# A fused convolution's first tiles: all seeds by VectorE, late x tails and late logits moved back, one head by ScalarE

## The diff under test

VectorE now makes the seed of tile 0 as well, from products of half the lanes; `whole`, `op_neg` and its sign column are gone. The two late tails on VectorE stand behind the halving of tile 0 instead of ahead of round 0. TensorE's later logits stand behind `first_points` of tile 3 instead of ahead of it, and the early ones between the last terms of tiles 0 and 1. The head of point 1 is made by ScalarE; VectorE's early tails, weight tails and coupler tails are reordered. One warm-up matmul fewer.

```diff
-WARM_MORE = 4
+WARM_MORE = 3
-SEEDED = 1
-NEG_COLS = (K - 1) * PW + SEEDED * P
@@ TensorE, first_sums
                 def piece(i, term, rows):
-                    if i < SEEDED:
-                        whole(op[0][:, :, 0, :], i, banks(i)[0], True, term, rows)
-                    else:
-                        *_, last = shared(0, 0, i, banks(i), True, term, rows)
+                    *_, last = shared(0, 0, i, banks(i), True, term, rows)
...
-                logits(0, True)
                 pe.wait_ge(w_tails[0], K)
-                for term in range(2):
-                    piece(2, term, range(K))
-                for i in range(SEEDED, 3):
+                for i in range(3):
+                    if i == 1:
+                        logits(0, True)
+                    if i == 2:
+                        for term in range(2):
+                            piece(2, term, range(K))
                     *_, upper, lower = shared(0, 0, i, banks(i), True, 2)
-                    upper.then_inc(m1_done, SEEDED + 1 if i == SEEDED else 1)
-                    lower.then_inc(m2_done, SEEDED + 1 if i == SEEDED else 1)
-                for i in range(SEEDED):
-                    whole(op[0][:, :, 0, :], i, banks(i)[0], True, 2)
-                pe.wait_ge(negated, 1)
-                for i in range(SEEDED):
-                    for term in range(len(TERMS)):
-                        whole(op_neg, i, banks(i)[1], True, term)
+                    upper.then_inc(m1_done, 1)
+                    lower.then_inc(m2_done, 1)
@@ TensorE, last_points and round_
-                if not begin or i >= SEEDED:
-                    pe.wait_ge(seeded, n * 2 * TILES + 2 * i + 2 + 2 * LOOK)
+                pe.wait_ge(seeded, n * 2 * TILES + 2 * i + 2 + 2 * LOOK)
...
                     last_points(i, n, begin)
-                    if begin and i == 1:
-                        logits(0)
                     if i < TILES - 2 and not (begin and i == 0):
                         first_points(i + 2, n, begin and i + 2 == FIRST_TILES)
+                        if begin and i == 1:
+                            logits(0)
@@ ScalarE
+            def second_head():
+                act.wait_ge(scale_ready, 1)
+                act.wait_ge(v_first[1], 2)
+                act.activation(v_head[:, 1, PW:PW + FIRST_PAIRS], v_pts[:, 1, 0:FIRST_PAIRS], ACT.Copy,
+                               scale=norm_scale[:, 0:1]).then_inc(h_zero[1], 1)
...
             for r in range(K):
                 bound_of(r)
+            second_head()
...
             w_heads_of_outer()
-            for k in range(2):
-                act.wait_ge(first_pt[k], 16 * FIRST_PARTS)
-            act.wait_ge(late_loaded, 16)
-            act.activation(op_neg[:, :, :], op[0][:, :, 0, 0:NEG_COLS], ACT.Copy, scale=sign).then_inc(negated, 1)
+            copy_m1(0, 0)
             rest_head(1)
+            copy_m1(1, 0)
             rest_head(0)
             exponentials(0, 0)
-            for i in range(SEEDED, 3):
-                copy_m1(i, 0)
+            copy_m1(2, 0)
@@ VectorE, round_
                     if begin and i == 0:
                         weight_sums(0, sel_now_parts, 0)
+                        input_tails_of(1, 1, 1)
+                        input_tails_of(0, 1, 2)
@@ VectorE, start
             first_input_point(0)
-            first_head(0)
+            first_head()
             weight_bound()
-            first_head(1)
+            input_tails_of(0, 0)
             scales()
-            input_tails_of(0, 0)
             input_tails_of(1, 0)
-            first_input_point(1)
-            input_tails_of(2, 0)
-            coupler_tails()
             for r in range(K):
                 w_tails_of(r)
+            coupler_tails()
+            input_tails_of(2, 0)
             input_tails_of(3, 0)
+            first_input_point(1)
+            seed(0, 0)
             dve.wait_ge(late_loaded, 16)
             with_bias(0, 0)
             maximum(0, 0)
             less_maximum(0, 0)
             w_tails_of_outer()
+            seed(1, 0)
             add_up(0, 0)
...
             weights(0, sel_now_parts, sel_copied, 0)
-            for i in range(SEEDED, 2):
-                seed(i, 0)
-            input_tails_of(1, 1, 1)
-            input_tails_of(0, 1, 2)
             round_(0, True, True)
```

More of the change, by code:

```diff
@@ L118, in program @@
         lanes_of = [consts[:, 3 * P + 2 * SETS + k:3 * P + 2 * SETS + k + 1] for k in range(2)]
-        late_consts = sb("late_consts", [P, P + SETS + C + 1])
+        late_consts = sb("late_consts", [P, P + SETS + C])
         eye_mat = late_consts[:, 0:P]
@@ L122, in program @@
         bias_all = late_consts[:, P + SETS:P + SETS + C]
-        sign = late_consts[:, P + SETS + C:P + SETS + C + 1]
         turn_half = [sb(f"turn_half{k}", [P, P]) for k in range(2)]
@@ L164, in program @@
         op = [sb(f"op{b}", [P, 2, 2, PADDED], F16) for b in range(2)]
-        op_neg = sb("op_neg", [P, 2, NEG_COLS], F16)
         m1_sb = sb("m1_sb", [P, LOOK, N])
@@ L222, in program @@
         h_first = sem("h_first")
-        h_zero = sem("h_zero")
+        h_zero = [sem(f"h_zero{k}") for k in range(2)]
         t_first = sem("t_first")
@@ L244, in program @@
         even_done = sem("even_done")
-        negated = sem("negated")
         low_done = sem("low_done")
@@ L340, in _ @@
             for k in range(2):
-                wait(h_zero, k + 1)
+                wait(h_zero[k], 1)
                 first_fill(k, 0)
@@ L396, in logits @@
                 if soon:
-                    pe.wait_ge(h_zero, 2)
+                    for k in range(2):
+                        pe.wait_ge(h_zero[k], 1)
                     pe.wait_ge(t_first, 2)
@@ L427, in shared @@
                         yield last
[L429 to L437, removed]
             def point_pair(b, j, t, dsts, fresh, begin=False):
@@ L719, in copy_m1 @@
                 act.activation(m1_sb[:, i % LOOK, :], pair[i % SETS_OF_BANKS][:, 0, :], ACT.Copy) \
-                    .then_inc(m1_copied, SEEDED + 1 if isinstance(n, int) and n == 0 and i == SEEDED else 1)
+                    .then_inc(m1_copied, 1)
             def last_products(n):
@@ L1053, in round_ @@
                     take_selection(n + 1)
-            dve.memset(diff_sq[:, :], 0.0).then_inc(seeded, 2 * (LOOK + SEEDED))
+            dve.memset(diff_sq[:, :], 0.0).then_inc(seeded, 2 * LOOK)
             dve.memset(var_eps[:, :], 0.0).then_inc(half_done, SETS_OF_BANKS)
@@ L1083, in first_input_point, with first_head @@
                 dve.scalar_tensor_tensor(v_out, even, twice_mean[:, 0:1], odd, ALU.subtract, ALU.add).then_inc(v_first[0], 1)
[L1085 to L1089, removed]
+            def first_head():
+                dve.wait_ge(v_first[0], 1)
+                dve.tensor_scalar(v_head[:, 0, PW:PW + FIRST_PAIRS], v_pts[:, 0, 0:FIRST_PAIRS], norm_scale[:, 0:1], None,
+                                  ALU.mult).then_inc(h_zero[0], 1)
             def input_tails_of(k, part, nth=0):
@@ L1093, in input_tails_of @@
                 if part == 0:
-                    dve.wait_ge(h_zero if k < 2 else h_first, k + 1 if k < 2 else k - 1)
+                    dve.wait_ge(h_zero[k] if k < 2 else h_first, 1 if k < 2 else k - 1)
                 else:
@@ L1315 @@
     late_constants = np.concatenate([eye, np.broadcast_to(np.asarray(L0_conv_coupler_b), (P, SETS)),
-                                     np.broadcast_to(np.asarray(L0_conv_bias), (P, C)), side], axis=1)
+                                     np.broadcast_to(np.asarray(L0_conv_bias), (P, C))], axis=1)
     host = {
```

## The computation

```python
# x: (8, 64, 48, 48); GroupNorm with 32 groups of 2 channels
v = group_norm(x)
sel = softmax(conv1x1(v, coupler_w) + coupler_b, axis=1)   # 8 weights per pixel
sel = sel / sel.sum(axis=1)
conv = conv3x3(v, w)                                        # 8 sets x 64 channels
conv = conv + bias
out = x + einsum('bschw,bshw->bchw', conv, sel)             # mix the 8 sets by pixel
```

## Baseline

| what | before |
|---|---|
| time, median of 3 runs | 313.87 us (313.59 to 314.26) |
| profiled execution, its own time | 315.18 us |
| its span | 313.4 us |
| TensorE busy | 307.0 us (98%) |
| VectorE busy | 265.8 us (85%) |
| GpSimd busy | 228.7 us (73%) |
| ScalarE busy | 114.3 us (36%) |
| granted TensorE clock | 1.00 |
| chain that ended last | TensorE 84%, VectorE 5%, GpSimd 4%, DMA 3%, ScalarE 2%, issue 1% |

### One profiled run, no edit

The page is one execution under the profiler, slowest core; times in us unless marked ns, Lnnn a source line. Parts: engine busy times, 40 slices in busy tenths (PEclk is TensorE's granted clock), DMA queues, the critical chain, the costliest instruction groups (busy, mean ns, idle before and its releaser), DMA issues.

```text
span 313.4 us, 7808 instructions
## 1 busy us (share of the span) xinstructions
PE 307.0 (98%) x2890; PEld 146.3 (47%) x2890; DVE 265.8 (85%) x470; ACT 114.3 (36%) x215; POOL 228.7 (73%) x328
## 2 busy tenths in 40 slices
PE   7999999999999999999999999999999999999995
PEld 7744444455444444444544444444544444444443
DVE  2798998798799987988799988888799988888886
ACT  1685473467021164557121164365221111111112
POOL 6504959999995899999943999999944799444443
PEclk9999999999999999999999999999999999999999
DMA  7228550035510830044510650025210470010002
GB/s 245 105 67 275 132 140 1 0 82 155 190 39 2 221 90 3 1 106 125 195 38 0 182 125 0 0 65 155 49 39 0 115 199 0 2 54 23 0 2 76
DMA packets 26093, 25.86 MB, mean 83 GB/s; under 512 B 1616, under 2 KB 21328, under 8 KB 25680
## 3 DMA queue, kind: packets, MB, share of 16 engines
q1 hardware_dynamic: 25632, 21.94, 26.4%
q10 hardware_dynamic: 432, 3.54, 3.0%
HBM read 10.93 MB, written 4.72 MB: 50 GB/s over the span
## 4 chain that ended last, share of the span: by engine, by line
PE 84%; DVE 5%; POOL 4%; DMA 3%; ACT 2%; issue 1%; SPq 0%; POOLq 0%; DVEq 0%; ACTq 0%
PE pair L424 78%; DMA x_raw<-x 2%; PE side L411 2%; PE pair L434 1%; POOL x_res L1213 1%; DVE half L964 1%; POOL quarter L1220 1%; POOL bias_part L1208 1%; DVE pair L930 1%; DVE pair L928 1%; POOL v_pts L1191 1%; DMA op<-v_tail 1%; POOL mixed L1224 1%; ACT pair L702 1%; ACT high L702 1%
## 5 line engine op out<-in xcount | busy, mean ns | idle before, releaser
L424 PE MATMUL pair<-w_head,op 64*128 64x512 f16 x1716 | 209.4, 376 | 0.7 <-DVE pair L930 0.6
L424 PEld LDWEIGHTS pair<-w_head,op 64*128 64x128 f16 x1716 | 83.0, 94 | 101.6 <-issue 2.7
L424 PE MATMUL pair<-w_tail,op 64*128 64x512 f16 x858 | 115.9, 376 | 0.0
L719 ACT ACTIVATE m_sb<-pair 128x512 f32<-128x512 f32 x71 | 42.4, 597 | 168.0 <-PE pair L424 168.0
L1220 POOL TENSOR_TENSOR quarter<-half 128x256 f32<-128x256 f32 x71 | 52.2, 735 | 45.6 <-DVE half L964 45.5
L424 PEld LDWEIGHTS pair<-w_tail,op 64*128 64x128 f16 x858 | 42.2, 94 | 50.4
L928 DVE TENSOR_TENSOR pair<-pair,m_sb 128x512 f32<-128x512 f32 x71 | 49.4, 695 | 18.0 <-ACT m_sb L719 17.9
L964 DVE TENSOR_TENSOR half<-pair,high 128x512 f32<-128x512 f32 x71 | 49.1, 692 | 9.8 <-ACT high L702 0.6
L944 DVE TENSOR_TENSOR pair<-pair,sel_now 128x512 f32<-128x512 f32 x69 | 48.1, 697 | 7.4 <-PE pair L424 6.0
L930 DVE TENSOR_TENSOR pair<-m_sb,pair 128x512 f32<-128x512 f32 x71 | 48.6, 685 | 0.0
L945 DVE TENSOR_TENSOR high<-pair,sel_now 128x512 f32<-128x512 f32 x69 | 47.0, 681 | 0.0
(11 more groups left out here) (127 smaller groups left out, 161.3 us busy)
## 6 DMA issues: line engine op xcount, KB each, us to landing
x_res<-x_pix SPq DMA_DIRECT2D x8, 576.0 KB, 5.8
op<-v_head SPq DMA_DIRECT2D x28, 150.0 KB, 4.7
op<-v_tail SPq DMA_DIRECT2D x28, 150.0 KB, 3.9
out<-y_out SPq DMA_DIRECT2D x7, 576.0 KB, 3.9
x_raw<-x ACTq DMA_DIRECT2D x3, 1152.0 KB, 6.1
x_raw<-x SPq DMA_DIRECT2D x3, 384.0 KB, 3.8
w_raw<-weight SPq DMA_DIRECT2D x3, 384.0 KB, 7.3
op<-v_head SPq DMA_DIRECT2D x8, 75.0 KB, 2.5
```

Source lines behind the costliest of these rows:

```text
L424: last = nc.tensor.matmul(dst, op[b][lanes, part, j, at:at + P], w[lanes, j, r, :], start=fresh and term == 0 and r == 0, stop=term == 2 a ...
L719: act.activation(m1_sb[:, i % LOOK, :], pair[i % SETS_OF_BANKS][:, 0, :], ACT.Copy) \
```

## Expected

Steady rounds were taken as TensorE-bound, the start as bound by a loop between engines. The third halving's 2.35 us delay moves the end by 2.3: 313.9 + 2.3 = 316.2 us, 8 times in 10 between 314.8 and 317.3.

## Measured

Slower: a run takes 0.73% more time than it did.

| | before | after |
|---|---|---|
| time, median (range) of 4 runs | 313.88 us (313.59 to 314.26) | 316.20 us (316.13 to 316.27) |
| ratio, 95% interval | | 1.0073 (1.0056 to 1.0090) |
| profiled execution, its own time | 315.18 us | 316.17 us |
| its span | 313.4 us | 314.3 us |
| TensorE's waits for VectorE ahead of its products | 0.6 us, one | 4.6 us, five |

A forecast was written before the change was run, and what follows sets the result against it.

The forecast's parts named there:

- the path forecast: Late tails on VectorE delay GpSimd's late tails and first quarter sum (ends 39.5), so the third halving starts 2.35 us late.
- VectorE could not follow TensorE: At the start, VectorE's work in series from about 21.2 puts the first weights at 27.4, not 25.2.
- The tails' delay: VectorE's two late tails, behind first halving and weight sums, end at 29.95 + 0.35 + 1.5 = 31.8, before at 27.9.
- the step that VectorE's chain and GpSimd's stretch of work carry the third halving's delay to the end: VectorE's chain to sel_now and GpSimd's gapless stretch bring the delay to TensorE's wait; the end moves by 2.3 us.
- closes a 0.4 us gap: On TensorE at the start: the tails' transfer starts about 1 us earlier, which removes a 0.4 us gap.
- its three terms (1.95, 0.4 and 0.25): TensorE's saving before the second stage: nine op_neg matmuls 1.95 us, closed gap 0.4, warm-up matmul 0.25; given as 2.7.
- The strongest other side: Early first weights keep GpSimd's start slip under its 1.5 us in hand; TensorE's saving stays: 312.0 us; chance of faster 0.10.

## Afterwards

### Why the prediction was right

- The main cause of the 2.3 us (313.88 to 316.20) is that the two late x tails of points 0 and 1 on VectorE now come behind the first halving. They start 3.5 us later, GpSimd's own late tails wait for them, and with these its first quarter sum, which must free a buffer before VectorE's third halving. VectorE stands idle 2.57 us there; before it didn't wait. This was the path forecast.
- It was shown from both sides. With the tails alone moved in the kernel before, it took 317.99 us against 313.64. With the tails and TensorE's later logits put back in the changed kernel it took 313.88 against 313.65, which is no difference that the runs show. With a third buffer for the halved result, which takes away the wait but not the late tails, it took 314.76 against 313.64. VectorE's seed of the first tile can't be the cost, since it stays in the kernel that took 313.88.
- The times forecast were: first weights 2.2 us later, first halving 1.4 us earlier, late tails' end 3.9 later, third halving 2.35 later, the end 2.3 later. Found, from the making of the scale: 2.1 later, 1.5 earlier, 3.5, 2.0, and the end 2.5 later by the profiles, 2.3 by the medians. That VectorE could not follow TensorE, and that TensorE's saving would be lost in waits, held: TensorE's work fell by 2.9 us, and its waits for VectorE rose from 0.6 to 4.6.
- Two terms were mis-sized and cancelled, so that the total fits to a tenth is partly luck. The tails' delay was 0.4 less: the halving came 0.1 us sooner than forecast, and the weight sums between it and the tails held VectorE for 0.07 us, where 0.35 was put in. Against it, the step that VectorE's chain and GpSimd's stretch of work carry the third halving's delay to the end was taken at one to one, and 0.5 us was added on the way, in two small operations with both inputs in SBUF, which lasted 0.67 and 0.52 us in place of 0.45 and 0.20 and ended just behind a GpSimd instruction.
- The step that the tails' earlier transfer "closes a 0.4 us gap" failed: TensorE waited 0.36 us for it after, 0.43 before. The products ahead of it also ended sooner: they took 1.6 us after, 2.0 before, which the forecast did not have. TensorE reached the second stage (the first products of points 2 and 3) 3.0 us earlier all the same, 12.4 us from the scale in place of 15.4, and then waited. The forecast was 2.7, and its three terms (1.95, 0.4 and 0.25) add up to 2.6.
- Nothing was said of a second effect of late tails, their late arrival at TensorE for tile 4 (a wait of 0.67 us). With two buffers it is hidden behind the wait for GpSimd. With three it is on the chain that ended last, and with two more slowed operations of VectorE it leaves the later weights 0.9 us late.
- The strongest other side, that the first weights come early enough to keep TensorE's saving, asked for GpSimd's start to slip by less than 1.5 us. It slipped by 3.5. Even with the tails and the later logits put back in their places, the rest of the change, with nine fewer products on TensorE and one more seed on VectorE, bought nothing (313.88 against 313.65). With the tails alone put back, the chain that ended last runs over VectorE for most of the time from 25 to 42 us, and TensorE is on it for 3.0 us only, from 29.35 to 32.35.

### What to carry to other kernels

When work is moved behind something on one engine, follow the engine that waits for it to the first buffer that it must free: here 1.5 us of work moved behind one halving cost 4.3 us alone, through GpSimd and a two-buffer ring. Products taken off TensorE in a stage where it will wait for the others anyway bought nothing here, and behind the idle time that they leave the clock fell in some executions. Where profiled executions differ in their loads at the start, compare stages from a common event, not from the start of the span.

### What the runs showed of the hardware

- With one idle piece of 2.5 us on TensorE, 8 of 11 executions of the same kernel had a mean granted clock of 0.995 or less and took 315.33 to 315.72 us; the other three took 314.14 to 314.49. In the profile of one of the eight the clock was at 0.50 (1.2 GHz) for some 3.4 us, from about 0.5 us behind the piece, and twelve products took 2.33 us in place of 1.47. With idle pieces of 0.75 and 0.87 us in its place, and the logits between them, it was 3 of 10. With 2.32 us ahead of the logits, in the kernel before with the tails alone moved, 3 of 4 had 0.993 or 0.994, and took no 1.3 us longer for it. The changed kernel itself, with a piece of 1.71 us, had 0.998 or more in all four runs, as it had with the tails one instruction further back (4 runs) and with a third buffer (7 runs), which have pieces of 1.71 and 1.70 us. Why it comes in some executions and not in others, these runs don't show.
- A VectorE operation of 0.20 us with both inputs in SBUF took 0.52 us beside a GpSimd instruction, and ended 0.05 us behind it.
